# ScalarE makes queries and z before it reads the z bank, and two shared pieces move ahead of the expert slots

**Profiler page.** One profiled execution on the slowest core, in us unless ns is written; L12 is line 12 of the kernel. 1 busy time (PEld: TensorE's weight loads), 2 busy tenths in 40 slices (PEclk: granted clock), 3 DMA queues, 4 the chain that ended last, 5 costly groups with the idle time before them and its releaser, 6 DMA issues.

```text
span 231.0 us, 5426 instructions
## 1 busy us (share of the span) xinstructions
PE 204.5 (88%) x1469; PEld 178.4 (77%) x1469; DVE 167.8 (73%) x630; ACT 124.0 (54%) x392; POOL 115.1 (50%) x163
## 2 busy tenths in 40 slices
PE   7678789788898999989679998999999999999961
PEld 7445556555666899979579888999999999899950
DVE  2539777898998777998427699777677777525995
ACT  3467898879587432432045755666566666511100
POOL 4355777586778677778301433444444444430000
PEclk9979999999999999999979999999999999999998
DMA  6869868679401122322132443444444443129963
GB/s 181 265 212 356 272 185 235 198 209 297 163 24 72 53 96 107 113 96 99 73 98 72 121 116 120 143 130 134 127 137 139 142 137 107 65 78 380 361 240 103
DMA packets 25597, 36.13 MB, mean 156 GB/s; under 512 B 5248, under 2 KB 20352, under 8 KB 25184
## 3 DMA queue, kind: packets, MB, share of 16 engines
q1 hardware_dynamic: 22160, 26.22, 37.4%
q0 software_dynamic: 3408, 9.57, 11.4%
HBM read 22.02 MB, written 13.75 MB: 155 GB/s over the span
## 4 chain that ended last, share of the span: by engine, by line
issue 30%; POOL 28%; DVE 13%; DMA 8%; PE 8%; ACT 7%; SPq 3%; POOLq 0%; DVEq 0%
POOL expert_out L518 16%; POOL slot_rows L456 10%; DVE x_all L926 4%; ACT att L559 4%; DMA y_all<-expert_out 3%; DVE nb L687 2%; PE bank L977 2%; DMA bias<-gate_bias 2%; PE bank L966 2%; PE bank L951 1%; DMA slot_rows<-z_all,desti 1%; DMA expert_out<-att,yi 1%; ACT z_all L576 1%; DVE stats L702 1%; DMA cr<-slot_rows 1%
## 5 line engine op out<-in xcount | busy, mean ns | idle before, releaser
L518 POOL DMA_INDIRECT expert_out<-att,yi x39 | 37.3, 956 | 55.7 <-ACT att L525 55.7
L456 POOL DMA_INDIRECT slot_rows<-z_all,desti x32 | 33.0, 1033 | 9.2 <-issue 9.2
L559 ACT ACTIVATE att<-bank,nb 128x256 f32<-128x256 f32 x64 | 29.3, 476 | 2.4 <-DVE nb L687 2.4
L951 PE MATMUL bank<-zTh,suh 128*128 128x256 f32 (+1 forms) x96 | 30.3, 315 | 0.0
L951 PE MATMUL bank<-uph,xh 128*128 x78 | 28.6, 367 | 1.4 <-DVE xl L889 0.9
L952 PE MATMUL bank<-zTl,suh 128*128 128x256 f32 (+1 forms) x96 | 27.4, 285 | 0.0
L953 PE MATMUL bank<-zTh,sul 128*128 128x256 f32 (+1 forms) x96 | 27.4, 285 | 0.0
L977 PE MATMUL bank<-att,vT 128*64 128x256 f32 x128 | 17.7, 396 | 10.3 <-POOL vT L481 10.3
L1044 PE MATMUL bank<-sd,s_hm 128*128 128x256 f32 (+1 forms) x96 | 23.6, 381 | 2.7 <-DVE x_all L814 2.7
L952 PE MATMUL bank<-upl,xh 128*128 x78 | 25.2, 323 | 0.0
L953 PE MATMUL bank<-uph,xl 128*128 x78 | 25.1, 322 | 0.0
(11 more groups left out here) (134 smaller groups left out, 579.7 us busy)
## 6 DMA issues: line engine op xcount, KB each, us to landing
cr<-slot_rows SPq DMA_DIRECT2D x39, 136.0 KB, 2.1
y_all<-expert_out SPq DMA_DIRECT2D x3, 1024.0 KB, 10.0
upl_raw<-up_wT SPq DMA_DIRECT2D x8, 352.0 KB, 3.4
cr<-ctx_kv SPq DMA_DIRECT2D x16, 128.0 KB, 3.5
crT<-ctx_kvT SPq DMA_DIRECT2D x16, 128.0 KB, 2.9
dnl_raw<-down_wT SPq DMA_DIRECT2D x8, 256.0 KB, 4.0
out<-x_all SPq DMA_DIRECT2D x16, 128.0 KB, 2.8
x_all<-x SPq DMA_DIRECT2D x1, 1024.0 KB, 6.9
```

The lines of the kernel that those rows point to most:

```text
L456: nc.gpsimd.indirect_dma_start(slot_rows, bass.IndirectOffsetOnAxis(ap=desti[:, k, t:t + 1], axis=0), z_all[:, t, :], None).then_inc(sent, 16)
L518: nc.gpsimd.indirect_dma_start(expert_out, bass.IndirectOffsetOnAxis(ap=yi[:, t:t + 1], axis=0), ys[t % 3], None).then_inc(y_out[t % 3], 16)
L559: last = nc.scalar.activation(att[:, j, m:m + D], ps_s[j][b][:, c * D:(c + 1) * D], ACT.Exp, bias=nb[:, j, n:n + 1], accum_out=rs[:, j, n: ...
L951: mm(o, ah, bh, start=(n == 0), stop=False)
```

**Old kernel.**

- median of 3 runs: 232.73 us (231.99 to 233.37)
- profiled execution, its own time: 232.78 us
- its span: 231.0 us
- mean granted clock of TensorE: 0.981 of full
- busy: PE / DVE / ACT / POOL: 204.5 / 167.8 / 124.0 / 115.1 us

**Reference program.**

```python
# x, ctx: (32, 64, 256); 8 experts, top 2; H = 176, HS = 352
h = layernorm(x)
s = einsum('bsd,bse->bde', h, ctx) / 16         # 256 x 256 for each batch entry
x = x + einsum('bde,bse->bsd', softmax(s, axis=1), ctx)
z = layernorm(x)                                 # 2048 x 256
y, g = split(z @ shared_gw.T)                    # 2 x 352
shared = silu(g) * y @ shared_dw.T
scores = sigmoid(z @ gate_w.T); idx = top2(scores + gate_bias)
w = scores[idx] / sum(scores[idx])
out = x + shared + sum over the two picked experts e of
      w_e * ((silu(g_e) * u_e) @ down_w[e].T)    # g_e, u_e = split(z @ up_w[e].T)
```

**Change tried.** On ScalarE a step before was: exponentials, z bank, queries and z, copies of weights. It becomes: exponentials, the copy of an expert's `up` weights if the step has one, queries and z, z bank. GpSimd does its indirect sends behind `deviations` in steps that also have an `expert_low`. `PAUSE` goes from 16 to 18: 17 shared pieces in place of 15 come ahead of the slots, piece 17 in place of 15 lies in the first slot, and six `up` pieces are left behind the slots in place of eight. The downs of tiles 8 and 9, both with piece 16, come ahead of the slots too.

```diff
-        PAUSE = SC * (NG - 3) + 1
+        PAUSE = SC * (NG - 2)
...
-            DOWNS[SC * (t // GT) + t % GT + SC + 1].append(t)
+            n = SC * (t // GT) + t % GT + SC + 1
+            DOWNS[n - 1 if n == PAUSE - 1 else n].append(t)
...
-        TAIL_TO = [0, 0, 0, 2, 5, 8, 10, 12, 14, 14, 15]
+        TAIL_TO = [0, 0, 0, 3, 5, 8, 9, 10, 13]
...
+            def send(p):
+                for at, t, k in SEND_STEP:
+                    if at == p:
+                        scatter(t, k)
...
-                if up_split(p - 1) is not None:
+                low = up_split(p - 1) is not None
+                if low:
                     expert_low(up_split(p - 1))
-                for at, t, k in SEND_STEP:
-                    if at == p:
-                        scatter(t, k)
+                else:
+                    send(p)
                 if live(p - 1) or live(p + 3):
                     deviations(p)
+                if low:
+                    send(p)
...
                 if live(p):
                     exponentials(p, 0)
                     exponentials(p, 1)
-                if p <= NT:
-                    from_z_bank(p)
+
+                if up_split(p) is not None:
+                    expert_high(up_split(p), False)
                 if live(p + 2) or live(p - 2):
                     normalised(p - 1)
-                if p > NT:
-                    from_z_bank(p)
+                from_z_bank(p)
                 if 1 <= p < DC + 1:
                     act.wait_ge(sw_in, 16)
                     copy(suh[:, p - 1, :], su_raw[:, p - 1, :]).then_inc(sw_high, 1)
-                if up_split(p) is not None:
-                    expert_high(up_split(p), False)
```

**After the run.** The kernel now needs 1.6% less time.

The changed kernel took 228.9 us, median of 10 runs (227.09 to 230.17), against 232.47 us of the kernel before, also 10 runs: ratio 0.9836, 95% interval 0.98 to 0.9871, so 3.6 us faster. A ratio is taken over the faster executions of both kernels and a median over all that are counted, so the two can differ by up to 0.3%. The profiled execution of the changed kernel has a span of 226.4 us, the one of before 231.0 us.

The account below looks back on a forecast made before the run. VectorE was taken to bound the loop after the change, with GpSimd's values and incoming transfers, and the stretch behind the slots; TensorE's work overfills its gap ahead of them. Sum: 232.73 - 1.5 + 0.5 - 1.8 = 229.9 us, range 227.4 to 232.0.

Parts of the forecast that it names:

- the three signs: Three stages: attention loop 1.5 us less, slots starting 0.5 us later, stretch behind the slots 1.8 us less.
- The loop: Attention loop: filling ScalarE's wait starts the next exponentials earlier and gives back a fifth of VectorE's 7.1 us wait, 1.5 us.
- the filled wait: Attention loop: weights' copy, queries and z fill ScalarE's 7.7 us of waits, nine times, ahead of reading the z bank.
- the limit behind it: Attention loop: VectorE, nearly full, then becomes the bound, as do GpSimd's values and incoming transfers; 1.5 us comes back.
- Ahead of the slots: TensorE before slot 0: 5.4 us of moved pieces overfill the 3.66 us gap by 1.7 us; net, slots start 0.5 us later.
- a faster piece behind it: Slot 0: its piece, 2.9 us after the gap, regains about 1.2 us with TensorE kept busy.
- Behind the slots: After the slots: VectorE is full, so two pieces fewer there save 1.8 us, though TensorE loses 5.4 us of work.
- the gaps: Behind the slots: perhaps 0.4 us of VectorE's gaps goes.
- the four operations: Behind the slots: two products and two adds of downs leave VectorE, 4 x 0.34 = 1.4 us.
- The slower outcome that was feared: Loop and slots: late z bank read, pieces stalling on VectorE, 2.5 us net; near 234.8 us; slower by over 0.5%: 0.09.

**Why the prediction was right.**

The forecast was 229.9 us, 2.8 us less than before, from three stages: 1.5 us less in the attention loop, 0.5 us more ahead of the expert slots, 1.8 us less behind them. Measured were 3.6 us less (228.9 against 232.47 us) in one comparison and 2.7 us (229.24 against 231.96 us) in another. **The change is faster for two separate reasons: a shorter attention loop (with only the order on ScalarE and GpSimd changed: ratio 0.9927, 0.9886 to 0.9967) and a shorter end (with only the two pieces, their downs and the adds moved: 0.9937, 0.9907 to 0.9966); both together gave 0.9836 and 0.9869 in the two comparisons.** The time and the three signs came as forecast. Within the stages two things did not: which engine sets the pace where the loop gains, and how much the loop and the end give.

**The loop: the filled wait right, the limit behind it wrong for the part that gains, the size too small.** ScalarE waited 7.7 us in nine steps, in front of a read of the z bank, while other work for it was ready behind that read. With the copy of the weights, the queries and z placed ahead of the read, that wait has left the list, and the exponentials, for which VectorE had waited 7.1 us (4.7 us after), come earlier. The prediction put a fifth of the wait at 1.5 us; from the first exponential of tile 3 to that of tile 15 the changed kernel took 47.55 us against 49.86, so 2.3 us less, and 47.59 us in a second trace. It also said that VectorE, nearly full, becomes the limit. The windows from tile 3 to tile 9 and from tile 10 to tile 15, before and changed, show where that holds (length, then busy us of PE, PEld, DVE, ACT, POOL, the clock, DMA share and GB/s):

```profile
22.20:47.50 25.30, 20.76 (x159) 14.44 (x160) 19.41 (x78) 23.12 (x78) 18.07 (x25) 1.00 0.72 220
52.60:72.06 19.46, 17.47 (x142) 12.58 (x140) 17.61 (x74) 15.80 (x60) 14.52 (x22) 1.00 0.52 146
```

```profile
21.57:44.85 23.28, 20.41 (x154) 14.20 (x154) 19.00 (x76) 23.01 (x78) 17.59 (x24) 1.00 0.75 234
49.31:69.12 19.81, 18.09 (x150) 13.09 (x148) 18.84 (x80) 15.81 (x61) 15.34 (x23) 1.00 0.58 167
```

From tile 3 to tile 9 the changed kernel gains 2.02 us. ScalarE, the fourth engine of the row, is busy 23.01 of 23.28 us there and VectorE only 19.00: ScalarE itself is the limit, its 2.2 us of waits for the bank are filled, and order alone can bring back little more. From tile 10 to tile 15 nothing is gained, 0.35 us is lost. There are no weights' copies in these steps, so queries come too early: 3.4 us of waits for the bank have become 4.0 us of waits of queries and z for `nm`, a small product of GpSimd that is made from VectorE's statistics. VectorE is busy 18.84 of 19.81 us there, which fits its being the limit, though no run tested it. The single interval between, from tile 9 to tile 10, gives the other 0.64 us. Each half of ScalarE's new order was also tried alone. From tile 3 to tile 9, placing only the copy behind the exponentials saves 1.79 us, placing only queries and z ahead of the read 1.17 us, both together 2.02 us.

The Trainium skill, PSUM — Partial Sum Buffer, section "Engine vs sequencer instructions", says that "ScalarE/VectorE/GpSimdE queues are strict FIFO". The traces agree: a copy that needed nothing of the z bank began at 46.82 us, behind a read of the bank at 45.50 us that had waited 0.70 us; placed ahead of it, in the kernel with only the copy moved, it began 0.1 us behind the start of the exponentials' last instruction (43.20 and 43.10 us).

**Ahead of the slots: right, a little less dear.** The prediction set the two more pieces with their downs, 2.7 us each and 5.4 us together, against TensorE's wait of 3.66 us for the first gathered rows and a faster piece behind it. From the first exponential of tile 15 to the transposes of slot 0 it became 46.44 us against 44.90, so 1.5 us longer (1.7 in the prediction). The piece in slot 0 then took 1.6 us in place of 2.9, since TensorE no longer stood still in front of it: the granted clock from 115 to 120 us was 0.66 before and 1.00 after. It was also 1.00 with the pieces alone, in two traces of two, and between 0.54 and 0.75 in the three other kernels that kept the gap. Net, slot 1 starts 0.26 us later against tile 15 (0.24, 0.35 and 0.37 in the other traces with the pieces moved; 0.5 in the prediction). The clock behind the gap varies from trace to trace, and in three of the four traces with the gap it was low in slot 1 too. Counted to the transposes of slot 5, from where on both kinds take the same 2.0 us a slot, the kernels with the gap took 55.02 to 55.78 us from tile 15 and those without it 55.55 to 55.68 us, so 0.35 us more in the mean.

The Trainium skill, TensorE: Matmul & The Clock Gate, section "What's actually happening", says that a gate sets TensorE's clock by how busy it has been, 1.2 GHz when idle and 2.4 GHz when busy. The traces agree as far as they go: after a gap of 3.66 us the stretch from 115 to 120 us had a clock of 0.66 of full, and without the gap it had 1.00.

**Behind the slots: right in kind, 0.5 us too small.** The prediction counted four operations less on VectorE, 1.4 us, and 0.4 us of its gaps. From the last scatter of experts' rows to the end it became 24.47 us against 26.80, 2.3 us less, although TensorE lost 5.4 us of work there: VectorE is the limit. These are the windows from the first add of an expert's row to the last, before and changed (columns as above):

```profile
211.17:228.87 17.70, 13.15 (x81) 11.26 (x79) 16.60 (x43) 1.53 (x4) 0.00 (x0) 1.00 0.77 283
```

```profile
209.23:224.20 14.97, 8.74 (x39) 6.51 (x37) 14.90 (x39) 0.77 (x2) 0.00 (x0) 0.75 0.87 318
```

The third figure with a count is VectorE: busy 16.60 and then 14.90 us, 1.7 less with 39 operations in place of 43; idle 1.10 us and then 0.07. The mis-sized terms are the gaps, put at 0.4 us and in fact 1.0, and the four operations, put at 1.4 us and in fact 1.7. Of the 1.10 us of idle time 0.69 us had been one wait, in a late piece, for ScalarE's result. With fewer pieces there, VectorE is hardly ever without an add to do. About 0.3 us are lost again, as the first add comes 7.3 us behind the last scatter and not 7.0.

**The slower outcome that was feared.** The prediction gave a chance to a kernel of 234.8 us: the late read of the z bank holds the loop up, and the pieces ahead of the slots stall on VectorE and cost 2.5 us. The loop did lose 0.35 us from tile 10 to tile 15, but it gained 2.02 us ahead of that, and the pieces cost 0.24 to 0.37 us.

**What the terms don't tell.** In the traces the three terms come to 2.3 - 0.3 + 2.3 = 4.3 us, more than the 3.6 and 2.7 us between medians. The traces of before and changed both have the full clock in the loop; the mean clock of the changed kernel's ten executions lay between 0.962 and 0.980, so they were not all alike. The slots scatter as well: they took 84.34 us before and 84.75 and 85.24 us in the two traces of the changed kernel, and the first part took 22.2, 21.6 and 20.3 us. With all or half of the new order and the pieces not moved, the slots took 84.79 to 85.23 us, but 0.58 to 1.01 us of that is slot 1 at the low clock, and without it they are no longer than before. In the changed kernel slot 1 is as short as before. Its 0.4 and 0.9 us come from slot 2, 1.89 us against 1.62 in every trace with the pieces moved, and from the single slots of 2.3 to 2.8 us, which stand at other places in each trace. What makes these long stays open.

**What to carry to other kernels.**

When an engine that starts its instructions in order waits at one of them while work behind it is ready, put that work ahead, and look at once at what the moved work itself waits for: here queries ran into a wait for `nm`, and the copy of the weights was what filled it. In the steps without a copy nothing filled it, and nothing was gained. Look in each stretch by itself at which engine is full: order can give back no more than the waits of that engine. Work can be moved into a gap of TensorE even if it overfills it, because what follows the gap can run faster: 5.4 us of work in a gap of 3.66 us made the slots start 0.2 to 0.4 us later. What the move is worth at the place it leaves goes by the engine that is full there: 5.4 us less on TensorE gave 2.3 us: 1.7 us of VectorE's own work and 1.0 us of its gaps, less some 0.3 us by which its adds began later.

**What the runs showed that was not expected.**

In the middle of the loop, TensorE's clock fell in some traces and not in others, with the same code of the loop. In four of the eight traces (the new order alone, only the copy of the weights moved, and both with only the pieces moved) it was at 0.50 to 0.72 of full in two neighbouring windows of 2 us between 44 and 50 us. What TensorE did just before was to stand still 1.28 or 1.29 us for GpSimd's values, in the step in which VectorE's routing delays them, and the eight attention products behind it took 1.83 to 1.98 us. In the four other traces, of the kernel before, the changed kernel (twice) and the one with only queries and z moved, TensorE stood still the same 1.29 us, the clock stayed full, and those products took 1.09 us. Where it fell, the interval from tile 9 to 10 took 6.3 to 6.6 us with the pieces alone or the copy alone moved, beside 5.10 us of the kernel before, and 5.35 us with the new order alone, beside 4.46 us of the changed kernel. The loop's code is the same before and with only the pieces moved, yet the clock fell in both traces of the second and not in the one of the first. So it is also open whether the fall is chance or belongs to a kernel, and no kernel was seen both with and without it. A difference of that size in one pair of traces can't be put down to the edit; cutting the spans into stages, and leaving out the one interval, took most of it away.
